# The cross attention's mask added by half-height products, and the first experts' weights read in fourteen pieces

### Which function is being tuned?

```python
x = x + attn(layernorm(x), w_Q, w_K, w_V)              # no mask
q, k, v = heads(layernorm(x) @ Wq.T + bq), heads(ctx @ Wk.T + bk), heads(ctx @ Wv.T + bv)
scores = einsum('bhqd,bhkd->bhqk', q, k) / sqrt(16)
p = softmax(where(mask, scores, -1e9))
x = x + einsum('bhqk,bhkd->bhqd', p, v) @ Wo.T + bo    # heads merged first
y = layernorm(x)
gate, expert = top1(y @ router)                        # 8 experts, F = 704
routed = sigmoid(gate) * y
x = x + silu(y @ ws1) * (y @ ws3) @ ws2 \
      + silu(routed @ w1[expert]) * (routed @ w3[expert]) @ w2[expert]
```

### What was edited?

The mask is kept a second time (`mhalves`): rows 0 to 63 and 64 to 127 lie side by side, on the partitions of each half of the array, put there by four transfers per batch from `madd`. Each mask product becomes products of 64 rows, one for each half of the array in turn. The first experts' weights are read in fourteen transfers, one at the end of each of the iterations 2 to 15. From iteration 16 on, a body of its own (`drain`) leaves out the steps that have ended, and both experts are split within iteration 17.

```diff
@@ SyncE
-        A_WR, A_RD, K_WR, K_RD, C_WR, C_RD = (16 * n for n in (4, 12, 2, 6, 2, 6))
+        A_WR, A_RD, K_WR, K_RD, C_WR, C_RD = (16 * n for n in (4, 12, 2, 10, 2, 6))
...
+        PIECES = [(0, w1, 0, 1), (F, w1, 1, 2), (W1, w3, 0, 1), (W1 + F, w3, 1, 2), (2 * W1, w2, 0, 3),
+                  (2 * W1 + 3 * D, w2, 3, FT - 1), (2 * W1 + (FT - 1) * D, w2, FT - 1, FT)]
+        def load_piece(eng, e, n):
+            first, w, k0, k1 = PIECES[n]
+            if k1 == FT:
+                eng.dma_start(raw[e][0:FR, first:first + D], w[e, k0 * P:F, :]).then_inc(expert_in[e], 16)
+                return
+            width = D if w is w2 else F
+            eng.dma_start(raw[e][:, first:first + (k1 - k0) * width].rearrange("p (k n) -> p k n", n=width),
+                          w[e, k0 * P:k1 * P, :].rearrange("(k p) n -> p k n", p=P)).then_inc(expert_in[e], 16)
...
                 stack(K2[:, q.par], k2_d, (0, 0, 1), SC, k_rd)
+                plain_wait(sp, mask_done, q.n(1, 1))
+                for k in range(2):
+                    for half in range(2):
+                        sp.dma_start(mhalves[64 * k:64 * k + 64, q.par, :, half, 0:SC],
+                                     madd[64 * half:64 * half + 64, q.par, :, 0:SC]).then_inc(k_rd, 16)
...
                 on(X0, load)
+                on.during(NB - 14, NB, expert_piece)
...
-                if i == 5:
-                    for e in range(EARLY):
-                        load_expert(sp, e)
@@ TensorE, max_cross
-                for k in range(2):
-                    mm(obs[k], identb, madd[:, q.par, t, 0:SC].unsqueeze(1).broadcast_to([P, 4, SC]), start=True,
-                       stop=False, skip_group_check=True)
+                for half in range(2):
+                    for k in range(2):
+                        at = slice(64 * k, 64 * k + 64)
+                        mm(obs[k], idents[at, half, :],
+                           mhalves[at, q.par, t, half, 0:SC].unsqueeze(1).broadcast_to([64, 4, SC]),
+                           start=(half == 0), stop=False, skip_group_check=True)
@@ TensorE, exp_cross
                 for t in range(TT):
-                    for k in range(2):
-                        mm(obs[k][:, :, t * P:t * P + P], madd[:, q.par, t, 0:SC],
-                           identb.unsqueeze(1).broadcast_to([P, 2, P]), start=(t == 0), stop=False,
-                           skip_group_check=True)
+                    for half in range(2):
+                        for k in range(2):
+                            at = slice(64 * k, 64 * k + 64)
+                            mm(obs[k][:, :, t * P + 64 * half:t * P + 64 * half + 64],
+                               mhalves[at, q.par, t, half, 0:SC],
+                               idents[at, 0, 0:64].unsqueeze(1).broadcast_to([64, 2, 64]),
+                               start=(t == half == 0), stop=False, skip_group_check=True)
@@ ScalarE, drain (VectorE likewise with expert_low, ahead of ff 4)
                 on(E, ff, 0)
-                if i == LAST - 3:
-                    expert_high(act, 0)
+                on.at(LAST - 3, expert_high, act, 0, (0,))
+                on.at(LAST - 3, expert_high, act, 0, (1,))
+                on.at(LAST - 3, expert_high, act, 0, (2,))
+                on.at(LAST - 3, expert_high, act, 1, (0,))
+                on.at(LAST - 3, expert_high, act, 1, (1,))
+                on.at(LAST - 3, expert_high, act, 1, (2,))
...
                 on(E, ff, 5)
-                if i == LAST - 3:
-                    expert_high(act, 1)
```

More of the change, by code:

```diff
@@ L76, in n, with __init__ @@
     def n(self, per, more):
-        return self.j * (2 * per) + (per * self.c + more)
+        return per * self.c + more
     def half(self, per, more):
-        return self.j * per + (per * (self.c // 2) + more)
+        return per * (self.c // 2) + more
 def before_iteration(per, j, i):
-    if isinstance(j, int):
-        return sum(n * min(max(i - stage, 0), NB) for stage, n in per.items())
-    return j * (2 * sum(per.values())) + sum(n * (i - stage) for stage, n in per.items())
+    return sum(n * min(max(i - stage, 0), NB) for stage, n in per.items())
 class Uses:
-    def __init__(self, order, but=()):
-        self.order = [u for u in order if u[1] not in but]
-        self.per = {s: sum(u[0] == s for u in self.order) for s, _ in self.order}
+    def __init__(self, orders, but=()):
+        self.orders = [[u for u in order if u[1] not in but] for order in orders]
+        self.per = {s: sum(u[0] == s for u in self.orders[0]) for s, _ in self.orders[0]}
     def before(self, batch, name):
-        at = self.order.index((batch.stage, name))
-        here = sum(not isinstance(batch.j, int) or live(s, batch.i) for s, _ in self.order[:at])
+        order = self.orders[batch.i >= NB]
+        here = sum(live(s, batch.i) for s, _ in order[:order.index((batch.stage, name))])
         return before_iteration(self.per, batch.j, batch.i) + here
@@ L182, in decoder_layer @@
         identb = part([P, P], BF16)
+        idents = part([P, 2, P], BF16)
         below = part([P, P], BF16)
@@ L260, in decoder_layer @@
         madd = part([P, 2, TT, SCP], BF16)
+        mhalves = part([P, 2, TT, 2, SCP], BF16)
         anyk, any9, nany = part([P, 2, TT]), part([P, TT]), part([P, 2, TT])
@@ L354, in decoder_layer @@
         block = es.enter_context(nc.Block())
[L358 to L365, removed]
+        M_ORDER = [[(C, "q"), (B, "v"), (A, "q"), (B, "maxT"), (E, "xT"), (E, "route"), (B, "ctxT"), (B, "O1"),
+                    (B, "v2"), (C, "P0"), (B, "mean"), (B, "xT")],
+                    [(C, "q"), (B, "v"), (B, "maxT"), (E, "xT"), (E, "route"), (B, "ctxT"), (B, "O1"), (B, "v2"),
+                    (C, "P0"), (B, "mean"), (B, "xT")]]
@@ new lines, in decoder_layer @@
+        A_ORDER = [[(E, "attnT"), (E, "out"), (A, "xT"), (A, "k"), (C, "maxT"), (B, "O0"), (B, "k2"), (E, "rank"),
+                    (B, "T0"), (B, "T1"), (C, "P1"), (C, "T0"), (C, "T1")],
+                    [(E, "attnT"), (E, "out"), (C, "maxT"), (B, "O0"), (B, "k2"), (E, "rank"), (B, "T0"), (B, "T1"),
+                    (C, "P1"), (C, "T0"), (C, "T1")]]
+        X_ORDERS = [[[(B, "max0"), (B, "max1"), (B, "max2"), (B, "max3"), (C, "max0"), (C, "max1"), (B, "exp0"),
+                      (B, "exp1"), (B, "exp2"), (B, "exp3"), (C, "exp0"), (C, "exp1")],
+                      [(B, "max0"), (B, "max1"), (B, "max2"), (B, "max3"), (C, "max0"), (C, "max1"), (B, "exp0"),
+                       (B, "exp1"), (B, "exp2"), (B, "exp3"), (C, "exp0"), (C, "exp1")]],
+                     [[(B, "max0"), (B, "max1"), (B, "max2"), (B, "max3"), (C, "max0"), (C, "max1"), (B, "exp0"),
+                      (B, "exp1"), (B, "exp2"), (B, "exp3"), (C, "exp0"), (C, "exp1")],
+                      [(B, "max0"), (B, "max1"), (B, "max2"), (B, "max3"), (C, "max0"), (C, "max1"), (B, "exp0"),
+                       (B, "exp1"), (B, "exp2"), (B, "exp3"), (C, "exp0"), (C, "exp1")]]]
@@ L366, in decoder_layer @@
         M_FREE, M_FULL = Uses(M_ORDER), Uses(M_ORDER, ("O0", "O1", "P0", "P1"))
         A_FREE, A_FULL = Uses(A_ORDER), Uses(A_ORDER, ("O0", "O1", "P0", "P1"))
-        X = [Uses(order) for order in X_ORDERS]
+        X = [Uses(orders) for orders in X_ORDERS]
         bankA, bankM = BANKS[:, 5, :], BANKS[:, 4, :]
         def home(q, name):
-            if (q.stage, name) in A_ORDER:
+            if (q.stage, name) in A_ORDER[0]:
                 return bankA, a_full, a_free, A_FULL, A_FREE
@@ L422, in decoder_layer, with over_iterations @@
         LINKS = {A0: 1, B: 8, C: 6, E: 17, D_: 1}
-        def over_iterations(eng, body):
+        def over_iterations(eng, body, drain):
             for i in range(LAST):
-                body(0, i)
+                (body if i < NB else drain)(0, i)
         class Iteration:
@@ L436, in __call__, with at, during @@
             def __call__(self, stage, step, *args):
-                if not isinstance(self.j, int) or live(stage, self.i):
+                if live(stage, self.i):
                     step(Batch(stage, self.j, self.i), *args)
+            def at(self, when, step, *args):
+                if self.i == when:
+                    step(*args)
+            def during(self, first, end, step):
+                if first <= self.i < end:
+                    step(self.i - first)
+        PIECES = [(0, w1, 0, 1), (F, w1, 1, 2), (W1, w3, 0, 1), (W1 + F, w3, 1, 2), (2 * W1, w2, 0, 3),
[8 more added lines that the diff above has]
+                          w[e, k0 * P:k1 * P, :].rearrange("(k p) n -> p k n", p=P)).then_inc(expert_in[e], 16)
         def load_expert(eng, e):
@@ L463, in expert_third, with pieces_of @@
                 yield raw[e][0:rows_, a:b], experts[0:rows_, at + a:at + b], experts[0:rows_, at + EW + a:at + EW + b]
+        def pieces_of(e):
+            return 16 * (len(PIECES) if e < EARLY else 4)
         def expert_high(act, e, thirds=range(THIRDS)):
             for n in thirds:
```

(215 more changed lines are left out.)

### Where does the old version spend its time?

One profiled execution on the slowest core, in us unless ns is written; L12 is line 12 of the kernel. 1 busy time (PEld: TensorE's weight loads), 2 busy tenths in 40 slices (PEclk: granted clock), 3 DMA queues, 4 the chain that ended last, 5 costly groups with the idle time before them and its releaser, 6 DMA issues. The chain is left out here.

```text
span 1136.7 us, 27274 instructions
## 1 busy us (share of the span) xinstructions
PE 1001.6 (88%) x9762; PEld 698.8 (61%) x9763; DVE 808.9 (71%) x1843; ACT 491.3 (43%) x896; POOL 428.0 (38%) x568
## 2 busy tenths in 40 slices
PE   2678899789999999999999999897768899999994
PEld 1544566556666666666766666664556567777773
DVE  4644987759788798797897887866558955555552
ACT  2245455253654645636536546354207622333231
POOL 3221254324535535445345253345342322332221
PEclk9889999979999999999999999899689999999998
DMA  6222122722313223223223132011427311112110
GB/s 186 59 69 71 44 68 76 187 65 60 84 52 86 75 48 94 76 39 89 66 66 83 47 81 74 26 36 53 152 72 256 126 57 56 55 57 62 55 42 1
DMA packets 131279, 86.78 MB, mean 76 GB/s; under 512 B 43438, under 2 KB 118847, under 8 KB 131168
## 3 DMA queue, kind: packets, MB, share of 16 engines
q1 hardware_dynamic: 124912, 70.40, 22.9%
q0 software_dynamic: 6256, 14.86, 4.3%
HBM read 58.35 MB, written 27.51 MB: 76 GB/s over the span
## 5 line engine op out<-in xcount | busy, mean ns | idle before, releaser
L1061 ACT ACTIVATE ALL<-BANKS 128x512 f16<-128x512 f32 (+5 forms) x263 | 129.5, 506 | 250.1 <-PE BANKS L638 67.1
L1365 DVE TENSOR_REDUCE ALL<-BANKS 128x4 f32<-128x1024 f32 x128 | 149.8, 1214 | 2.5 <-PE BANKS L721 2.0
L872 PE MATMUL BANKS<-ALL 128*128 128x256 f16 (+1 forms) x1152 | 145.6, 277 | 3.3 <-DVE ALL L1474 2.4
L1007 PE MATMUL BANKS<-ALL 128*128 x936 | 146.1, 313 | 1.3 <-DVE ALL L1605 1.3
L1111 ACT ACTIVATE ALL<-BANKS 128x1024 f32<-128x1024 f32 x128 | 123.5, 1017 | 23.4 <-PE BANKS L739 23.4
L872 PEld LDWEIGHTS BANKS<-ALL 128*128 128x128 f16 (+1 forms) x1152 | 108.6, 101 | 30.5 <-issue 15.4
L1007 PEld LDWEIGHTS BANKS<-ALL 128*128 128x128 f16 x936 | 91.4, 98 | 46.2 <-issue 1.7
L1758 POOL DMA_INDIRECT out<-ALL x39 | 42.3, 1083 | 187.9 <-DVE ALL L1590 183.3
L1695 POOL CAST ALL<-ALL 128x256 f16<-128x256 f32 x96 | 41.0, 427 | 190.3 <-DVE ALL L1474 190.3
L1667 POOL TENSOR_SCALAR ALL<-ALL 128x2 f32<-128x2 f32 x48 | 11.4, 238 | 236.4 <-DVE ALL L1288 236.4
L647 PE MATMUL BANKS<-ALL 128*128 128x256 f16 (+1 forms) x768 | 79.9, 259 | 21.4 <-DVE ALL L1312 13.5
(11 more groups left out here) (177 smaller groups left out, 1852.5 us busy)
## 6 DMA issues: line engine op xcount, KB each, us to landing
ALL<-qk_parts SPq DMA_DIRECT2D x192, 64.0 KB, 2.2
ALL<-in_w SPq DMA_DIRECT2D x16, 704.0 KB, 6.4
qk_parts<-ALL SPq DMA_DIRECT2D x64, 128.0 KB, 2.0
token_rows<-ALL SPq DMA_DIRECT2D x16, 512.0 KB, 3.5
ALL<-q_parts SPq DMA_DIRECT2D x96, 64.0 KB, 2.4
ALL<-in_w SPq DMA_DIRECT2D x8, 640.0 KB, 8.4
ALL<-in_x SPq DMA_DIRECT2D x16, 256.0 KB, 7.2
q_parts<-ALL SPq DMA_DIRECT2D x32, 128.0 KB
```

Of the source, the lines that this page charges most:

```text
L872: last = mm(BANKS[0:r, 6 + k, n * S:n * S + S], (S1, S3)[n][w][:, c, f * P:f * P + r], xTp[xp][:, c, :], start=(m == c == 0), stop=(m == 2 ...
L1007: last = mm(BANKS[:, bank + n, 0:FH], gTp[xp][:, q.ring % 2, k, :], experts[:, bass.ds(e + (w * EW + first + k * F + n * FH), FH)], start= ...
L1061: act.activation(dst, src, ACT.Copy, scale=scale).then_inc(sem_, 1)
L1365: v.tensor_reduce(m1.rearrange("p t (k g) -> p k t g", k=2)[:, :, :, g], score_banks(g).rearrange("p k (t s) -> p k t s", t=TT), AX.X, ALU ...
```

### What were the times without the change?

| | |
|---|---|
| time, median of 3 runs | 1143.84 us (1143.45 to 1144.5) |
| profiled execution | 1138.58 us, span 1136.7 us |
| TensorE busy | 1001.6 us, 88% |
| VectorE busy | 808.9 us, 71% |
| ScalarE / GpSimd busy | 491.3 / 428.0 us, 43% / 38% |
| 398 to 443 us: TensorE, VectorE busy; granted clock; DMA share | 43.31, 37.99 of 45.00 us; 1.00; 0.29 |
| 219 to 264 us: the same | 33.23, 24.12 of 45.00 us; 0.85; 0.38 |
| 784 to 810 us (drain): the same | 20.45, 19.50 of 26.00 us; 0.80; 0.30 |

### What did the forecast say?

The prediction took TensorE to bound the steady iterations (busy 43.31 of 45 us) and summed 12 + 16 + 2 - 1 = 29 us saved, giving 1115 us, range 1104 to 1129.

### Did it help?

New time over old: 0.9847, so faster.

Four runs of the changed kernel took 1122.36 to 1129.06 us, median 1124.71; four runs of the kernel before on the same chip took 1142.25 to 1144.5 us, median 1143.64. The ratio is 0.9847, with a 95% interval of 0.982 to 0.9873: about 17.5 us less, 14.5 to 20.6 by the interval; the two medians differ by 18.9 us. The profiled execution took 1122.36 us (span 1120.5 us, against 1136.7 before).

The account below looks back on a forecast made before the run.

Parts of the forecast that it names:

- the stall: Around iteration 5 TensorE waits 11.7 us for the stacked cross queries during the weight burst; reading in pieces takes back 12 us.
- the lower clock: Where the weights of two experts are read in one burst, the granted clock falls to 0.85; no separate time given.
- the exponent step: Cross attention's exponent score step with half-height mask: about 0.54 instead of 0.88 us, 0.34 us saved; 16 us remain.
- the last of the four steps: Last exponent step per batch brings nothing: x1's transposes wait for an operand from a VectorE and GpSimd chain starting earlier.
- The row maxima's steps: Cross maxima steps save a change of height, 0.1 us each; VectorE, busy there without a gap, keeps most: 2 us.
- the drain: ScalarE and VectorE split both experts in one iteration, and the shared FFN's evacuations wait behind: 1 us net loss.

### Why the predicted gain of 29 us came out at 17.5 us

The main cause of the gain is that the stall behind the burst of weight reads is all but gone. With only the experts' reads cut into fourteen pieces, the kernel before fell by 13.4 us, and the two iterations around the burst by 14.3 us. Eight transfers, 4.3 MB in all, were issued in one go, and each of the large ones took about 12.8 us to land, just when the stacked cross queries were due; TensorE waited 11.7 us at one go for them, and its granted clock over these iterations was 0.93 instead of 1.00. The prediction gave 12 us for the stall and named the right wait. It saw the lower clock, but put no time on it; the same products were 2.6 us longer there. A little of the stall is left in the changed kernel, 2.8 us in two waits, which the pieces alone do not show.

The first step that failed in size is the exponent step, in which TensorE adds the mask and then forms the scores with the keys on the partitions, four times per batch. The prediction put it at 0.54 us instead of 0.88, the time of the self attention's eight half-height products, and counted three of the four steps: 16 us. Its streaming was right: the mask's products fell from 0.54 to 0.25 us. But products of full height stand on either side of each step, and the change of height, which was paid inside the step, is now paid on entering it: behind the same ranking products the mask's first product starts 0.10 us later instead of 0.02, and 0.09 us later than before at the other three steps too. Here the Trainium skill, "TensorEngine Tiling (Array Packing)", Key Properties, bears: a change of tiling mode drains TensorE, a change of tile within the mode does not. The trace agrees, with 0.10 us to the first product of another height and 0.02 to one of the same height. The 0.54 us, read from one start to the next, began after that entry and so did not hold it.

The three steps that count gave 0.15, 0.25 and 0.21 us, 0.61 where the prediction had 1.02. Of the missing 0.41, the entries are 0.26; a wait for ScalarE behind the first step is about 0.07, by the starts; the rest is that a step takes 0.56 us and not 0.54. With the exponent's mask put back to full height an iteration lost 0.63 us: 10 us over 16 batches. With two such steps placed side by side, the second mask followed the first step's scores after 0.29 us, no later than full-height products do (0.31), so that no entry is paid behind half-height work.

The prediction let the last of the four steps bring nothing, and that was right. Of its 0.22 us, 0.20 went into the gap ahead of the transposes of x1, which start 0.06 us after VectorE has normalised x1, as before. The row maxima's steps, where the mask is added too, were put at 2 us, with most of their gain kept by VectorE; they are worth 0.07 us per batch, 1 us in all. VectorE, which the prediction had busy there without a gap, had gaps of 0.33 and 0.23 us there before the change, and TensorE does not wait for its maxima in the steady iterations. By the starts, only the step behind another half-height step escapes the change of height, and the FFN step behind it gives half of the gain back.

The second step that failed in size is the drain, the iterations from 17 on, put at 1 us. With both experts split in one go, ScalarE is taken for 8.09 us and VectorE for 10.10 us, ahead of the copies of FFN and head results out of the accumulation banks, on which TensorE depends; TensorE waited 6.4 and 5.7 us, and the drain grew from 68.9 to 74.9 us. The prediction named this wait and took 1 us for what is left of it in the end; the delay was 10 us at its largest (the head transposes behind the second wait start 33.7 us into the drain instead of 23.4) and only 4 us of it came back. With expert 1 split in its old place the drain took 68.4 us and the kernel about 6.4 us less than the changed one. The change, without this part, would have been worth about 24 us.

A term that the prediction did not have: the identities for the half-height products are five more GpSimd instructions ahead of the first steps, and TensorE's wait there grew from 8.9 to 10.4 us, 1.5 us.

The parts together: 14 for the stall, 10 and 1 for the mask, less 6 for the drain and 1.5 for the start, are 17.5 us, where the prediction had 12, 16 and 2, less 1. They come from different executions and leave out the rest of the stall, so that their meeting the ratio to the tenth is chance; its interval is 14.5 to 20.6 us. The stall, 2 us larger than predicted, hides a part of what the other terms missed.

### What carries over to other kernels?

A wait that ends once, in one iteration, can be worth more than a saving in every iteration: look at the longest single wait before the busiest engine's sum. When products change between full and half height, count the changes along the whole order of the engine, not inside the step that is rewritten; a step read from start to start leaves out its entry. Work that is "only moved" in a drain is free only if nothing queued behind it on the same engine feeds the engine that sets the end.

### What did the runs show of the hardware that was not expected?

The same instructions took different times at the start and in the drain, with the granted clock: iteration 16 took 42.12 us at 0.98 in one profile and 45.11 us at 0.92 in another. The first 94 us did so too: with the pieces alone, whose start has the instructions of the kernel before, the stretch from 43.4 us to the first cross maxima took 50.58 us at 0.80 against 45.70 us at 0.93. What sets the clock there was not tried; in both places TensorE had idle gaps (busy 35.72 of 42.12 us, and 33.18 of 45.70 us), and in the steady iterations, where it is nearly always busy, all profiles show 1.00, and kernels with the same TensorE instructions there agree within 0.2 us (403.33 and 403.48 us; 397.01 and 396.81 us). That is why the parts above were compared between iterations 6 and 15, and it may be why four runs of the changed kernel spread over 6.7 us.
